# One reciprocal and one spread for all heads of a wide attention, and a new order of steps, in a two-sample decoder kernel

## Chip, cores and metric

One Trainium2 chip, 8 cores. Each core runs the same program on its own 2 of the 16 samples; there is no traffic between cores. The time is the device time of the slowest core, in microseconds (us).

## What is computed

For each sample, rows x of 128 tokens by 256 features pass through a pre-norm decoder in float32:

```
x = x + self_attention(layernorm(x))              # 16 heads of 16, causal
x = x + cross_attention(layernorm(x), ctx)        # 16 heads of 16, with biases
x = x + ffn(layernorm(x)), where ffn is, twice:
    q, k, v = shift_token(x) @ wqkv               # 8 heads of 64
    q, k    = l2norm, scale, rotary_xpos
    x = x + softmax(causal(8 q k^T)) v @ wo       # local attention, window 128 = one block
    h = layernorm(shift_token(x)) @ w1 + b1; a, g = split(h)
    x = x + (a * gelu(g)) @ w2 + b2               # hidden width 682
```

## The kernel before

The two samples of a core are independent. The program is cut into named steps, and one table, `ORDER`, lists the steps of both samples (`0:` and `1:`). Every engine walks the table in that order and issues those steps that it has a part in. So the table alone sets each engine's queue: an engine that waits for one sample's step holds back everything behind it, the other sample's steps too. Semaphores carry all dependences.

The phases are SELF and CROSS (the "wide" attentions), LOCAL0 and LOCAL1, each local one followed by its MLP. A sample has 4 PSUM banks.

- Wide attention. TensorE makes the scores of 4 quads of 4 heads (L672). For each quad j: VectorE takes the negated maximum (`quad_max`, L893), ScalarE does 4 exponentials, each with its row sum through the accumulator (`exponentials`, L1054, into `rsum[j]`), TensorE transposes the 4 blocks (L696), VectorE copies them out (`read_pT`, L912). The rest is the inverse row sums: VectorE takes the reciprocal of 4 sums of the quad (`reciprocals`, L906), GpSimd copies each value over its head's 16 columns (`spread_shares`, L1126, 128x64 for a quad), and once the 4 quads are spread TensorE transposes the 128x256 `share` (L705) and ScalarE copies it out (`read_shares`, L1071). `attend` (L717) multiplies the transposed probabilities by the values, `read_outputs` (L919) multiplies that by the transposed shares, and the output projection (L744) and `add_back` (L938) follow.
- Local attention. The heads are projected in two groups (L752), squared (ScalarE, L1075), summed (L943, L946), rotated (L953, L959, L964), the keys normalised (L971) after GpSimd's power -1/2 (L1169), transposed (L767) and copied out (L1083). Then the same softmax steps run on 2 groups of 4 heads: L684, L896 and L900, L1054, L696, L1065, L906, L1126 (here 128x256 for a group, 64 columns for a head), L705, L1071, L728, L919.
- The layer norm is `statistics` (VectorE, L835 to L840), `deviations` (GpSimd, L1115), `normalise` (VectorE, L862). `transpose rows` is L575 and its copies are L1016 and L1020, L1021. The MLP is L778, L792, ScalarE's gelu L1092, L988, L801. A table load of ScalarE is at L1097.

In what follows s0 and s1 are samples 0 and 1, and q0 to q3 the quads.

## Time and profile before

| | us |
|---|---|
| median of 3 runs | 149.02 |
| lowest and highest | 148.34, 150.96 |
| the profiled execution's own time | 148.38 |
| its span on the slowest core (core 5) | 146.8 |
| spans of all 8 cores | 145.9 to 146.8 |
| TensorE busy (share of the span) | 131.4 (89%) |
| VectorE, ScalarE, GpSimd busy | 93.1, 77.4, 38.7 |

The span runs from the first to the last instruction of a core; 1.6 us of the execution's own time lie around it. A core's trace lists each instruction with its start, duration, engine, line, operation, written and read buffers, and, in square brackets, how long its engine stood idle before it and what ended that. A float32 matmul appears as two records, so 4 transposes are listed as 8 or, merged with a gap in the records, as x4. The four banks of a sample read as "pair" in all rows.

### The profile page before, as it was taken

The numbers are of one execution on the slowest core, as the hardware profiler recorded it, in microseconds if no ns is written. First come the engines' busy times: TensorE is split into PE (matmuls) and PEld (weight loads), VectorE is DVE, ScalarE is ACT, GpSimd is POOL, SyncE is SP. The second block draws the span as 40 slices with busy tenths as digits, with TensorE's granted clock in tenths as the row PEclk, the third lists the DMA queues.
The fourth block names the chain that finished last, engine by engine and source line by source line (L and its number), as shares of the span: only waits on it lengthen the run. The fifth ranks groups of instructions, "written<-read, shape, count | busy, mean of one in ns | idle before, by whom it ended". The sixth has DMA issues, their size and how long they took to land.

```text
span 146.8 us, 3455 instructions; the slowest of 8 cores (145.9 to 146.8 us)
## 1 busy us (share of the span) xinstructions
PE 131.4 (89%) x980; PEld 102.5 (70%) x980; DVE 93.1 (63%) x248; ACT 77.4 (53%) x291; POOL 38.7 (26%) x77
## 2 busy tenths in 40 slices
PE   5998889999687699699998899999999998899992
PEld 4575756866475487484775798999685676699991
DVE  0333678796888659978855555339769864655332
ACT  3112899723948821458787422332488978521430
POOL 6110012120157304606602030007305702450000
PEclk9999999999999999999999999999999999999999
DMA  3798899999994000000000000000000000000002
GB/s 68 154 316 225 231 297 225 294 290 369 339 307 154 4 0 0 4 0 0 0 4 0 2 0 0 4 0 0 2 4 0 0 2 0 4 0 0 0 4 71
DMA packets 6721, 12.40 MB, mean 84 GB/s; under 512 B 1756, under 2 KB 5552, under 8 KB 6192
## 3 DMA queue, kind: packets, MB, share of 16 engines
q1 hardware_dynamic: 6272, 12.06, 27.2%
q10 hardware_dynamic: 432, 0.13, 0.5%
q8 instruction: 9, 0.15, 0.4%
q14 instruction: 8, 0.07, 0.2%
HBM read 11.92 MB, written 0.26 MB: 83 GB/s over the span
## 4 chain that ended last, share of the span: by engine, by line
PE 59%; ACT 12%; DVE 10%; issue 9%; DMA 4%; POOL 3%; SPq 1%; DVEq 1%; ACTq 0%; POOLq 0%
PE pair L792 13%; PE pair L752 10%; ACT probs L1054 9%; PE pair L801 7%; PE pair L744 5%; DMA X<-in_x 4%; PE pair L696 3%; PE pair L717 3%; PE pair L684 3%; PE pair L728 2%; PE pair L672 2%; PE pair L582 2%; PE pair L705 2%; PE pair L767 2%; POOL rn L1169 2%
## 5 line engine op out<-in xcount | busy, mean ns | idle before, releaser
L1054 ACT ACTIVATE probs<-pair,negmax 128x128 f32<-128x128 f32 x64 | 22.6, 395 | 6.2 <-DVE negmax L893 6.2
L752 PE MATMUL pair<-w_qkv,xL 128*128 128x256 f32 (+1 forms) x80 | 23.0, 426 | 0.1
L792 PEld LDWEIGHTS pair<-hT,w 128*128 128x128 f32 (+1 forms) x176 | 21.9, 190 | 0.7
L792 PE MATMUL pair<-hT,w 128*128 128x128 f32 (+1 forms) x176 | 22.4, 275 | 0.0
L1169 POOL TENSOR_TENSOR rn<-ss,minus_half 128x8 f32<-128x8 f32 x8 | 14.2, 1772 | 29.0 <-DVE ss L946 29.0
L1092 ACT ACTIVATE gate<-pair,b 128x128 f32<-128x128 f32 (+1 forms) x24 | 8.7, 367 | 21.4 <-PE pair L792 21.4
L752 PEld LDWEIGHTS pair<-w_qkv,xL 128*128 128x128 f32 x80 | 14.3, 190 | 4.0 <-issue 2.6
L696 PE MATMUL pair<-ident,probs 128*128 128x128 f32 x96 | 14.4, 278 | 2.5 <-ACT probs L1054 2.4
L1126 POOL COPY share<-rec 128x64 f32<-128x64 f32 (+1 forms) x24 | 7.5, 321 | 29.9 <-DVE rec L906 29.9
L1054 ACT ACTIVATE probs<-pair,negmax,rn 128x128 f32<-128x128 f32 x32 | 14.3, 463 | 1.6 <-DVE negmax L900 1.6
L1054 ACT ACTIVATION_READ_ACCUMULATOR probs<-pair,negmax 128x1 f32 x64 | 15.0, 235 | 0.0
L696 PEld LDWEIGHTS pair<-ident,probs 128*128 128x128 f32 x96 | 10.6, 140 | 6.1 <-issue 5.5
L1115 POOL TENSOR_TENSOR rstd<-vare,minus_half 128x1 f32<-128x1 f32 x10 | 5.5, 547 | 30.7 <-DVE vare L840 30.7
L988 DVE SCALAR_TENSOR_TENSOR heads_T<-pair,b,gate 128x128 f32<-128x128 f32 x20 | 6.9, 348 | 10.1 <-ACT gate L1092 9.9
L893 DVE TENSOR_REDUCE negmax<-pair 128x4 f32<-128x512 f32 x16 | 10.4, 684 | 4.3 <-PE pair L672 4.3
L801 PE MATMUL pair<-w,heads_T 128*128 128x256 f32 x40 | 11.7, 385 | 0.0
L912 DVE COPY pT<-pair 128x512 f32<-128x512 f32 x16 | 10.6, 677 | 0.3 <-issue 0.3
L1075 ACT ACTIVATE sq<-pair 128x512 f32<-128x512 f32 x8 | 4.8, 604 | 9.8 <-PE pair L752 9.8
L744 PE MATMUL pair<-wo_loc,oT 128*128 128x256 f32 x32 | 7.9, 389 | 0.0
L943 DVE TENSOR_REDUCE ss<-sq 128x8 f32<-128x512 f32 x8 | 5.5, 682 | 3.0 <-ACT sq L1075 3.0
L801 PEld LDWEIGHTS pair<-w,heads_T 128*128 128x128 f32 x40 | 6.5, 191 | 0.5
L1054 ACT ACTIVATION_READ_ACCUMULATOR probs<-pair,negmax,rn 128x1 f32 x32 | 6.7, 209 | 0.0
(110 smaller groups left out, 230.2 us busy)
## 6 DMA issues: line engine op xcount, KB each, us to landing
w_qkv<-in_w_qkv SPq DMA_DIRECT2D x2, 1536.0 KB, 14.0
w<-in_w SPq DMA_DIRECT2D x2, 1386.0 KB, 13.7
w<-in_w SPq DMA_DIRECT2D x2, 640.0 KB
wo_loc<-in_wo_loc SPq DMA_DIRECT2D x2, 512.0 KB, 13.2
w_self<-in_w_self SPq DMA_DIRECT2D x3, 256.0 KB, 6.3
w_cross<-in_w_cross SPq DMA_DIRECT2D x1, 768.0 KB, 7.1
X<-in_x SPq DMA_DIRECT2D x2, 128.0 KB, 4.6
C<-in_ctx SPq DMA_DIRECT2D x2, 128.0 KB, 6.2
```

Of the source, the lines that this page charges most:

```text
L696: last = pe.transpose(to, m.probs[j][:, h, :], ident[:])
L744: last = pe.matmul(m.B[PROJ_BANK[phase]][:, 0:D], m.oT[:, t, :], w[:, t, :], start=t == 0, stop=t == tiles - 1)
L752: last = pe.matmul(bank[:, at:at + width], m.xL[:, k, :], w_qkv[l][:, k, col:col + width], start=k == 0, stop=k == KT - 1)
L792: last = pe.matmul(bank[0:n, at:at + P], w_1[l][:, k, col:col + n], m.hT[:, k, :], start=k == 0, stop=k == KT - 1)
L801: last = pe.matmul(m.B[2][:, 0:D], m.hid[f], w_2[l][:, f, :], start=f == 0, stop=f == FT - 1)
L893: dve.tensor_reduce(m.negmax[j][:], m.B[j].rearrange("p (h c) -> p h c", h=QUAD), AX.X, ALU.max, negate=True).then_inc(m.s_negmax_ready, 1)
L912: dve.tensor_copy(m.pT[j][:].rearrange("p h c -> p (h c)"), m.B[j]).then_inc(m.s_pT_ready[j], 1)
L988: dve.scalar_tensor_tensor(m.hid[f][0:nf, :], bank[0:nf, 0:P], b_1[0:nf, l, 0, f:f + 1], m.gate[f % 3][0:nf, :], ALU.add, ALU.mult).then_i ...
L1054: last = act.activation(m.probs[j][:, h, :], block, ACT.Exp, scale=scale, bias=m.negmax[j][:, h:h + 1], accum_out=m.rsum[j][:, h:h + 1])
L1092: act.activation(m.gate[f % 3][0:nf, :], bank[rows, at:at + P], ACT.Gelu, bias=b_1[rows, l, 1, f:f + 1]).then_inc(m.s_gate_ready, 1)
L1126: pool.tensor_copy(to, rec).then_inc(m.s_spread, 1)
L1169: pool.tensor_tensor(m.rn[:, g].rearrange("p w h -> p (w h)"), m.ss[:, g].rearrange("p w h -> p (w h)"), minus_half[:], ALU.pow).then_inc( ...
```

## The change

Three things.

1. Row sums and their reciprocals are kept in one 128x16 tile per sample, in the order of the heads. In a wide attention VectorE takes one reciprocal of 128x16 once all 4 quads have their sums, and GpSimd makes one copy of 128x256 from it. Before there were 4 reciprocals of 128x4 and 4 copies of 128x64.
2. In a local attention there is still one reciprocal (128x4) and one GpSimd copy (128x256) per group; the copy's source is now in head order, so that source and target are walked in the same order. TensorE still gets its shares by transposing the `share` tile against the identity, as before.
3. `ORDER` is rewritten nearly throughout.

```diff
-            def reciprocals(m, phase, j):
-                dve.wait_ge(m.s_probs_ready, BEFORE[phase] + j + 1)
-                dve.reciprocal(m.rec[j][:], m.rsum[j][:]).then_inc(m.s_rec_ready, 1)
+            def reciprocals(m, phase, g=0):
+                quads, at, n = (QUAD, 0, 2 * HEADS) if phase <= CROSS else (g + 1, g * QUAD, QUAD)
+                dve.wait_ge(m.s_probs_ready, BEFORE[phase] + quads)
+                dve.reciprocal(m.rec[:, at:at + n], m.rsum[:, at:at + n]).then_inc(m.s_rec_ready, 1)
...
-            def spread_shares(m, phase, j):
-
-                pool.wait_ge(m.s_rec_ready, BEFORE[phase] + j + 1)
-                if phase <= CROSS:
-                    to = m.share[:, 0:D].rearrange("p (t i e d) -> p i t e d", t=KT, i=QUAD, e=2)[:, j]
-                    rec = m.rec[j][:].rearrange("p (t e) -> p t e", t=KT).unsqueeze(3).broadcast_to([P, KT, 2, QK_DIM])
-                else:
-                    to = m.share[:, j * HALF:(j + 1) * HALF].rearrange("p (u j d) -> p j u d", u=PAIRS, j=2)
-                    rec = m.rec[j][:].rearrange("p (j u) -> p j u", j=2).unsqueeze(3).broadcast_to([P, 2, PAIRS, DH])
-                pool.tensor_copy(to, rec).then_inc(m.s_spread, 1)
+            def spread_shares(m, phase, g=0):
+                n, at = (2 * HEADS, 0) if phase <= CROSS else (QUAD, g * QUAD)
+                pool.wait_ge(m.s_rec_ready, SHARES_BEFORE[phase] + g + 1)
+                pool.tensor_copy(m.share[:, g * D:(g + 1) * D].rearrange("p (h d) -> p h d", h=n),
+                                 m.rec[:, at:at + n].unsqueeze(2).broadcast_to([P, n, D // n])).then_inc(m.s_spread, 1)
...
-                                          bias=m.negmax[j][:, h:h + 1], accum_out=m.rsum[j][:, h:h + 1])
+                                          bias=m.negmax[j][:, h:h + 1], accum_out=m.rsum[:, at:at + 1])
...
-                pe.wait_ge(m.s_spread, BEFORE[phase] + (QUAD if phase <= CROSS else g + 1))
+                pe.wait_ge(m.s_spread, SHARES_BEFORE[phase] + g + 1)
...
-0: exponentials 0 1, row sums 0 0, transposes 0 0, spread shares 0 0
...
+0: row sums 0, transposes 0 3, read transposes 0 2, spread shares 0, read transposes 0 1, transpose shares 0
```

In the new program these lines are numbered 11 to 18 lower: L744 is L731 there, L752 is L739, L1054 is L1043.

The order of TensorE between the shares of the self attention and the first cross scores, before (pair_0 is s0, pair_1 is s1):

```order
L575 MATMUL pair_0<-ident,xn 128x128 x2
L705 MATMUL pair_1<-ident,share 128x128 x2
L582 MATMUL pair_0<-xT,w_cross 128x128 x4
L717 MATMUL pair_1<-pT_1,V 32x128 x16
L672 MATMUL pair_0<-wide,qT 128x256 x8
L582 MATMUL pair_1<-cT,w_cross 128x128 x4
L744 MATMUL pair_1<-wo_self,oT 128x256 x2
```

and now:

```order
L692 MATMUL pair_1<-ident,share 128x128 x2
L611 MATMUL pair_0<-wo_cross,b_v 128x256 x2
L569 MATMUL pair_1<-cT,w_cross 128x128 x4
L562 MATMUL pair_0<-ident,xn 128x128 x2
L704 MATMUL pair_1<-pT_1,V 32x128 x16
L569 MATMUL pair_0<-xT,w_cross 128x128 x4
L731 MATMUL pair_1<-wo_self,oT 128x256 x2
L659 MATMUL pair_0<-wide,qT 128x256 x8
```

The context keys and the output projection of s1 have moved ahead of s0's cross scores.

TensorE at the end of the cross attentions and the start of LOCAL0's projections, before:

```order
L705 MATMUL pair_0<-ident,share 128x128 x2
L717 MATMUL pair_0<-pT_0,Vc 32x128 x16
L744 MATMUL pair_0<-wo_cross,oT 128x256 x2
L696 MATMUL pair_1<-ident,probs_1 128x128 x12
L575 MATMUL pair_0<-ident,Y 128x128 x2
L696 MATMUL pair_1<-ident,probs_1 128x128 x4
L752 MATMUL pair_0<-w_qkv,xL 128x256 x4
L705 MATMUL pair_1<-ident,share 128x128 x2
L717 MATMUL pair_1<-pT_1,Vc 32x128 x16
L752 MATMUL pair_0<-w_qkv,xL 128x256 x4
L744 MATMUL pair_1<-wo_cross,oT 128x256 x2
L752 MATMUL pair_0<-w_qkv,xL 128x512 x2
```

and now:

```order
L692 MATMUL pair_0<-ident,share 128x128 x2
L704 MATMUL pair_0<-pT_0,Vc 32x128 x16
L683 MATMUL pair_1<-ident,probs_1 128x128 x8
L731 MATMUL pair_0<-wo_cross,oT 128x256 x2
L683 MATMUL pair_1<-ident,probs_1 128x128 x4
L692 MATMUL pair_1<-ident,share 128x128 x2
L704 MATMUL pair_1<-pT_1,Vc 32x128 x16
L562 MATMUL pair_0<-ident,Y 128x128 x2
L731 MATMUL pair_1<-wo_cross,oT 128x256 x2
L739 MATMUL pair_0<-w_qkv,xL 128x256 x8
L562 MATMUL pair_1<-ident,Y 128x128 x2
L739 MATMUL pair_0<-w_qkv,xL 128x512 x2
```

All of s1's cross attention now stands ahead of s0's head projections, which come in one piece.

ScalarE in LOCAL0's softmax, before (heads_T: the transposed heads; Vl: the values; pT: the transposed probabilities):

```order
L1083 COPY heads_T<-pair_0 128x512
L1054 ACTIVATE probs_0,rsum_0<-pair_0,negmax_0,rn 128x128 x4
L1075 ACTIVATE sq<-pair_1 128x512
L1065 COPY pT_0<-pair_0 128x512
L1054 ACTIVATE probs_0,rsum_0<-pair_0,negmax_0,rn 128x128 x4
L1083 COPY heads_T<-pair_1 128x512
L1079 COPY Vl<-pair_1 128x512
L1065 COPY pT_0<-pair_0 128x512
L1071 COPY scale<-pair_0 128x256
L1083 COPY heads_T<-pair_1 128x512
L1071 COPY scale<-pair_0 128x256
L1054 ACTIVATE probs_1,rsum_1<-pair_1,negmax_1,rn 128x128 x8
```

and now:

```order
L1072 COPY heads_T<-pair_0 128x512
L1043 ACTIVATE probs_0,rsum<-pair_0,negmax_0,rn 128x128 x4
L1072 COPY heads_T<-pair_1 128x512
L1054 COPY pT_0<-pair_0 128x512
L1068 COPY Vl<-pair_1 128x512
L1043 ACTIVATE probs_0,rsum<-pair_0,negmax_0,rn 128x128 x4
L1060 COPY scale<-pair_0 128x256
L1072 COPY heads_T<-pair_1 128x512
L1054 COPY pT_0<-pair_0 128x512
L1043 ACTIVATE probs_1,rsum<-pair_1,negmax_1,rn 128x128 x4
L1060 COPY scale<-pair_0 128x256
L1043 ACTIVATE probs_1,rsum<-pair_1,negmax_1,rn 128x128 x4
```

The squares of s1's second group have moved ahead of the first exponentials, and s0's second share copy stands between s1's two groups.

## Rows read from the trace of the kernel before

**Rows 1.** Busy time by stretch: PE, PEld, DVE, ACT, POOL, clock, DMA share, GB/s.
```profile
12.00:36.00 24.00, 22.04 (x219) 17.09 (x220) 16.93 (x41) 14.64 (x77) 2.87 (x11) 1.00 0.92 273
36.00:54.00 18.00, 14.05 (x134) 10.29 (x136) 14.08 (x38) 12.90 (x70) 6.96 (x24) 1.00 0.52 177
54.00:84.00 30.00, 27.24 (x196) 19.57 (x187) 22.50 (x59) 17.85 (x55) 10.00 (x10) 1.00 0.01 1
84.00:106.00 22.00, 22.00 (x148) 19.18 (x147) 12.84 (x35) 6.82 (x19) 4.86 (x5) 1.00 0.00 1
106.00:128.00 22.00, 20.54 (x146) 14.86 (x146) 15.78 (x42) 17.76 (x54) 8.38 (x10) 1.00 0.01 2
128.00:144.00 16.00, 16.00 (x119) 14.88 (x117) 6.87 (x22) 4.50 (x13) 2.00 (x3) 1.00 0.00 1
```
**Rows 2.** Groups of instructions by shape: the reciprocals and the spreads.
```profile
L1126 POOL COPY share<-rec 128x256 f32<-128x256 f32 x8 | 3.9, 481 | 12.6 <-DVE rec L906 12.6
L1126 POOL COPY share<-rec 128x64 f32<-128x64 f32 x16 | 3.7, 241 | 17.4 <-DVE rec L906 17.3
L906 DVE RECIPROCAL rec<-rsum 128x4 f32<-128x4 f32 x24 | 3.8, 168 | 2.8 <-ACT probs L1054 2.6
```
**Rows 3.** Who waited for whom, TensorE's waits for the spread.
```profile
PE pair L705 <- POOL share L1126: 0.4, 2, 0.2
```
**Rows 4.** Timeline, 30 to 51 us: s0's cross attention begins, ScalarE's exponentials.
```profile
30.18 0.41 PE L575 MATMUL pair<-ident,xn 128*128 128x128 f32 x2
...
31.19 1.13 PE L582 MATMUL pair<-xT,w_cross 128*128 128x128 f32 x8
...
32.30 1.08 PE L717 MATMUL pair<-pT,V 128*32 128x128 f32 x32
...
33.53 1.15 PE L672 MATMUL pair<-wide,qT 32*128 32x256 f32 x16
...
35.52 0.37 ACT L1054 ACTIVATE probs<-pair,negmax 128x128 f32<-128x128 f32 x1 [3.76 <-DVE negmax L893]
36.74 0.42 DVE L938 TENSOR_TENSOR X<-pair,X 128x256 f32<-128x256 f32 x1
...
39.64 0.50 ACT L1026 COPY Vc<-pair 128x128 f32<-128x128 f32 x2
...
50.29 0.29 ACT L1054 ACTIVATION_READ_ACCUMULATOR probs<-pair,negmax 128x1 f32 x1
```
**Rows 5.** Timeline, 45 to 58 us: both samples leave the cross attention.
```profile
47.41 0.42 DVE L938 TENSOR_TENSOR X<-pair,XB 128x256 f32<-128x256 f32 x1 [0.23 <-PE pair L744]
...
51.41 1.96 PE L752 MATMUL pair<-w_qkv,xL 128*128 128x256 f32 x8
...
57.57 0.42 DVE L938 TENSOR_TENSOR X<-pair,XB 128x256 f32<-128x256 f32 x1
```
**Rows 6.** Timeline, 65 to 84 us: LOCAL0's softmax, up to the first MLP matmul.
```profile
65.02 0.48 ACT L1054 ACTIVATE probs<-pair,negmax,rn 128x128 f32<-128x128 f32 x1
...
68.59 0.69 DVE L943 TENSOR_REDUCE ss<-sq 128x8 f32<-128x512 f32 x1
...
72.21 0.43 DVE L971 TENSOR_TENSOR wide<-wide,rn 128x256 f32<-128x256 f32 x1
...
78.27 0.20 ACT L1054 ACTIVATION_READ_ACCUMULATOR probs<-pair,negmax,rn 128x1 f32 x1
...
83.82 1.05 PE L792 MATMUL pair<-hT,w 128*128 128x128 f32 x8
```
**Rows 7.** Timeline, 122 to 129 us: the same two last points of LOCAL1.
```profile
122.86 0.20 ACT L1054 ACTIVATION_READ_ACCUMULATOR probs<-pair,negmax,rn 128x1 f32 x1
...
128.37 1.05 PE L792 MATMUL pair<-hT,w 128*128 128x128 f32 x8
```
**Rows 8.** Timeline: a spread beside VectorE work on SBUF operands.
```profile
115.94 0.69 DVE L964 TENSOR_TENSOR wide<-wide 128x512 f32<-128x512 f32 x1
...
116.05 0.83 POOL L1126 COPY share<-rec 128x256 f32<-128x256 f32 x1
```

More of the change, by code:

```diff
@@ L223 @@
-0: attend 2 0
-1: read heads 0 0, local values 0, add heads 0 1
-0: transposes 2 1
-1: mask 2 0
-0: row sums 2 1, read transposes 2 1
-1: normalise keys 0 1, scores 2 0
-0: spread shares 2 1, read shares 2 0
-1: transpose heads 0 1, maximum 2 0
+1: read outputs 1
+0: normalise 2, transpose rows 2
+1: output projection 1
+0: read rows 2, project heads 0 0
+1: add 1, statistics 2
+0: project heads 0 1
+1: deviations 2
+0: squares 0 0
+1: normalise 2
+0: sums 0 0
+1: transpose rows 2
+0: project values 0, rotate 0 0
@@ L312 @@
[L312 to L328 removed]
+0: sums 1 1, read heads 1 0
```

396 lines of the change are left out of this document (189 added, 207 removed).

## The prediction

> **What bounds the kernel now.** The page's totals come first: TensorE is busy for 131.4 of 146.8 us, VectorE for 93.1, ScalarE for 77.4. So TensorE bounds the kernel, and since no matmul is removed, the change can only give back time in which TensorE stands idle. The second view is the busy time by stretch, which says where that is. The reader is to see three kinds of stretch [rows 1]. From 84 to 106 and from 128 to 144 us (the MLPs) TensorE is busy all the time: nothing to win. From 12 to 36 it misses 2.0 us, from 36 to 54 4.0, from 54 to 84 2.8, from 106 to 128 1.5: 10.1 us in all, at the full granted clock (1.00). The rest of its idle time is the start, until the first input lands, and the last sum with its output. Third, the waits [rows 3]: TensorE waits only 0.4 us in all for spread shares, the thing that the edit touches. Last the timelines: the cross attentions' exponentials run from 35.52 to 50.58 on ScalarE [rows 4], 15.1 us for 8 quads of 1.4, so some 4 us of that stretch are other work and waiting. So what counts is when each softmax starts and whether ScalarE and VectorE run through.
>
> **The edit of the shares.** VectorE loses 16 reciprocals of 0.168 us and gains 4, so 12 x 0.168 = 2.0 us; GpSimd loses 16 copies of 0.241 and gains 4 of 128x256, which take 0.481 on average in the local attentions, 3.9 - 1.9 = 2.0 us [rows 2]. The price is on the chain after the last exponential of a wide attention: the copy is 0.24 longer than a quad's. Beside that run the last probability copies of VectorE, of 128x512, which the attention also needs, so I put this at 0; without that cover it costs 4 x 0.24 = 1.0 us. The reciprocal of 128x16 is not in the trace: below, the 128x4 one with 0.168; above, keys of 128x256 with 0.43 [rows 6]; I take 0.2, since 16 columns are nearer to 4, and 4 of them move nothing. The 2.0 us of VectorE are worth at most 2.0 and at least 0, because VectorE idles 7.1 us of the 24 before 36 and is tight only later; what they give is in the walk below.
>
> Of the copies of the local attentions, 0.481 on average, one stands out: at 116.05 a spread took 0.83 us, beside VectorE's sum of two SBUF operands that began at 115.94 [rows 8]. By the Trainium skill ("SBUF — State Buffer", section "SBUF: two separate sides") VectorE with two SBUF inputs and a GpSimd operation that reads SBUF lock each other out of a shared port pair for a whole instruction; the trace agrees with that row. By it each of the four local spreads that meets such a sum costs some 0.4 us more; it is a rival below.
>
> **The new order, worked through** with the trace's durations (a hand-over between engines 0.1 to 0.15 us).
>
> Self attention: the same to 0.15 us. s1's keys come one maximum and one copy later on VectorE, but their wait is covered by s1's values and masks on TensorE, and s0's addition stays where it was.
>
> Start of the cross attention. TensorE now does s1's context keys (1.1 us) ahead of s0's `transpose rows`: it starts at 31.4, not at 30.18 [rows 4]. Behind its 0.41 come attend s1 (1.08), the cross queries (1.1) and, new here, s1's output projection, four passes of 256 columns and again some 1.0 [rows 4]; then s0's scores, at 35.0 against 33.53. VectorE first finishes s1's addition and statistics, so the first maximum ends at 37.1 and the first exponential starts at 37.2, against 35.52: 1.7 us late. What is bought: s1's addition at 35.05 instead of 36.74 [rows 4], so that s1's scores are ready at 42.05, before s0's exponentials end.
>
> ScalarE then runs through. Three quads took 35.52 to 39.64, 1.37 each [rows 4]. 8 x 1.38 = 11.0, with a row copy 0.37, the values 0.47 and a share copy 0.38 makes 12.3: it ends at 49.5 against 50.58. Gain 1.1 us.
>
> End of the cross attention. s0's share copy now stands behind s1's third quad: 48.1, then multiply, project: s0's addition at 50.0 against 47.41, 2.6 late. s1 follows at 54.85 against 57.57, 2.7 early [rows 5]. But TensorE, which had s0's head projections at 51.41, now comes to them at 54.7, behind s1's output projection. In the meantime it idles for about 1.0 us at 52.3 and more before. It then has 7 us in one piece.
>
> LOCAL0. s1's rows are normalised at 57.35, and from there VectorE never stops: one group's sum of squares, rotation, addition and keys took 68.59 to 72.64 with another group's keys (0.43) among them, and 0.17 of waiting for its own result, which the new order fills: 3.45 [rows 6]. Four of them, two maxima with their scaling (0.95 each) and a reciprocal (0.17) are 15.9, so the last keys end at 73.2 against 72.64: 0.6 late, since none of the 12 reciprocals saved lies here. ScalarE has s0's first exponentials at 68.2 instead of 65.02, since the first maximum stands behind two rotations. From there it is the tight one: 4 local quads of 1.75 are 7.0, two head copies, two probability copies and the values (5 x 0.585) 2.9, two share copies 0.76, and 0.4 of waits, as VectorE's second maximum is late: 79.3 against 78.47 [rows 6]. On TensorE part of that lies beside its own work, and the first MLP matmul follows at 84.55 against 83.82: 0.75 us late.
>
> MLP 0 holds the same matmuls, back to back: 0.75 stays. LOCAL1 starts s0's scores before s1's heads, so its first exponentials come more than 1 us earlier, but the second group has to wait for s1's heads and their copies, and ScalarE ends at 123.2, as before (123.06) [rows 7]. At its end the first half of s1's output projection, 0.9 us, now lies in a wait of TensorE, ahead of the MLP's transposes; half of that counts, -0.5: the first MLP matmul at 128.6 against 128.37. The last 16 us are full of TensorE work and end alike.
>
> **Sum.** +0.75 - 0.5 = +0.25 us; the gain of 1.1 at 49.5 is spent by the order after it. My walk rounds each hand-over upward, and it has about ten on its chain, 0.04 each: -0.4. On the profiled execution's 148.38 that is 148.2. The median of the runs, 149.02, is 0.64 above that execution; I add half of it: 148.5.
>
> **Rivals.**
> A. The lead survives. VectorE's 2.0 us come off inside LOCAL0 and the cross attention, where it is busy for 14.1 of 18 and 22.5 of 30 us, and the 1.1 us at 49.5 stays. For: all idle time of TensorE between 36 and 84, 6.8 us, hangs on such chains; against: the 1.1 was followed by an empty TensorE. 149.02 - 3.1 = 145.9.
> B. ScalarE's queue in LOCAL0 and LOCAL1 makes it slower. A head or probability copy that is just missed stands behind a whole quad of exponentials (1.75 us), and s1's heads wait for it. Place: the copies between s0's first and second group. It decides once s0's second group starts later than 73 us. One such miss in each layer is 3.5 us, on top of 148.5: 152.0. For: the first exponentials of LOCAL0 are 3.2 us late already; against: VectorE feeds both.
> C. Spreads meet two-operand sums. 4 to 8 local copies 0.4 us longer, on the path in half of them: +1.2, 149.7. In TensorE's waits such a copy has cost 0.2 at the most [rows 3]. By the skill's rule of the shared port pair these are the ones that lose.
> D. The change doesn't do what it says. Its words name stationary columns of step zero on TensorE for the local attentions; the code still has GpSimd's copy, and the instruction order holds all 8 of them. If TensorE had taken them, GpSimd would lose another 3.9 us [rows 2] and each share would come 0.5 us earlier, on the path in two of them: 147.5. I give that nothing, since the code is there to read; it only means that no gain comes from there.
>
> **How the numbers follow.** The forecast, 148.5, has 0.58; A 0.24; B 0.10; C 0.08; D 0. A measurement of this kernel can tell about 2%, 3.0 us: faster than 146.0, slower than 152.0. Half of A and 0.02 of the forecast lie below: 0.14. Half of B and 0.01 of C lie above: 0.06. The rest, 0.80, is within 2%. The range reaches nearly to A's 145.9 below and above over C to the start of B: 146.0 to 150.8; the unknown costs (1.0 for the copies, 0.5 for the walk) are inside.
>
> **What would show it.** Right: the exponentials of the cross attentions in one piece, ending near 49.5; s1's last head keys of LOCAL0 near 73.2; s0's head projections at 54 to 55; TensorE full in both MLPs with the first matmuls near 84.6 and 128.6. Wrong: the first MLP matmul before 82.8 (A) or after 86 (B); spreads of 0.8 us followed by waiting transposes of shares (C); a wait of TensorE for the 128x256 spread in a wide attention, which would undo my zero for it.

## The result

Before 148.97 us (15 runs, 148.15 to 165.88), changed 150.33 us (15 runs, 149.44 to 153.78): ratio 1.0094, 95% interval 1.0069 to 1.0119. The changed kernel is 1.4 us slower, less than 2%, and more than the measurement's spread. The forecast was 148.5, no change.

The profiled execution took 150.45 us, its longest span 148.9 (core 2). Two cores show a granted clock of 0.989, the other six 0.998 or more. In what follows I compare cores at full clock, that is 0.998 or more: six cores of the changed kernel with a median span of 147.6, eight of the kernel before with 146.35. So about 1.25 us are the program's own.

Busy time by stretch on core 1 of the changed kernel, columns as in [rows 1]:

```profile
12.00:36.00 24.00, 22.74 (x223) 17.61 (x221) 17.78 (x40) 13.99 (x75) 2.62 (x5) 1.00 0.85 237
36.00:54.00 18.00, 12.61 (x139) 9.54 (x140) 12.88 (x28) 12.91 (x71) 4.82 (x16) 1.00 0.64 218
54.00:84.00 30.00, 27.51 (x175) 19.02 (x174) 22.00 (x59) 17.81 (x54) 9.69 (x10) 1.00 0.00 1
84.00:106.00 22.00, 21.48 (x152) 19.43 (x152) 12.18 (x35) 8.64 (x22) 4.67 (x5) 1.00 0.01 1
106.00:128.00 22.00, 21.02 (x141) 14.60 (x140) 15.22 (x42) 16.05 (x50) 6.24 (x8) 1.00 0.01 2
128.00:144.00 16.00, 15.68 (x116) 14.32 (x115) 7.11 (x23) 4.50 (x13) 3.39 (x5) 1.00 0.00 1
```

Against [rows 1], TensorE has 0.7 us more in the first stretch and 1.4 less from 36 to 54. A table of stretches can't say more here, for a few missing matmul records weigh as much as the differences. What can is the distance between instructions that both programs have. Timeline of core 1, changed kernel, 35 to 72 us, for [rows 4, 5]:

```profile
35.92 0.37 ACT L1043 ACTIVATE probs<-pair,negmax 128x128 f32<-128x128 f32 x1 [4.68 <-DVE negmax L880]
...
48.71 0.42 DVE L926 TENSOR_TENSOR X<-pair,XB 128x256 f32<-128x256 f32 x1
...
52.33 0.41 PE L562 MATMUL pair<-ident,Y 128*128 128x128 f32 x2 [1.34 <-DVE Y L849]
...
53.51 2.79 PE L739 MATMUL pair<-w_qkv,xL 128*128 128x256 f32 x12
...
53.84 0.42 DVE L926 TENSOR_TENSOR X<-pair,XB 128x256 f32<-128x256 f32 x1 [1.66 <-PE pair L731]
...
56.15 0.41 DVE L849 TENSOR_SCALAR Y<-X,mv,rstd 128x256 f32<-128x256 f32 x1 [0.80 <-POOL rstd L1104]
56.63 0.69 DVE L931 TENSOR_REDUCE ss<-sq 128x8 f32<-128x512 f32 x1
...
71.42 0.43 DVE L959 TENSOR_TENSOR wide<-wide,rn 128x256 f32<-128x256 f32 x1 [0.17 <-DVE wide L952]
```

s0's cross sum is late and s1's early, as forecast; TensorE waits 1.34 us for s0's normalised rows; s0's head projections begin at 53.51. s1's rows are normalised at 56.56, s0's sum of squares follows at once, and the last keys begin at 71.42. In TensorE's waits for the spread the changed kernel has 0.9 us, against 0.4 in [rows 3]; all three lie in the wide attentions (core 1):

```profile
PE pair L692 <- POOL share L1109: 0.9, 3, 0.4
```

The table gives, for cores at full clock, the distance from one marked instruction to the next, worked out from the timelines of each trace. It is the median over the cores; behind the first row nearly all agree within 0.1. The first row depends on when the first input lands: it spreads from 26.2 to 27.3 over the cores of the kernel before, so its differences say nothing. "Sum of squares" is s0's first L943 (L931 in the new program) of LOCAL0.

| from ... to | before | edit alone (e4) | changed |
|---|---|---|---|
| start to s0's self sum | 26.80 | 26.55 | 26.63 |
| to s0's first LOCAL0 sum of squares | 26.89 | 27.18 | 30.00 |
| to the end of the last LOCAL0 exponential | 24.24 | 24.14 | 21.57 |
| to the first MLP0 matmul | 5.34 | 5.07 | 5.61 |
| to the end of the last LOCAL1 exponential | 39.25 | 39.27 | 39.08 |
| to the first MLP1 matmul | 5.31 | 5.81 | 5.66 |
| to the last sum | 15.96 | 15.96 | 16.54 |

Within that first row, from s0's first self exponential to its self sum, it is 12.21 us before, 12.02 with the edit alone and 12.20 in the changed kernel. Counted from that exponential, the changed kernel loses 0.7 us up to the first MLP0 matmul (-0.01 + 3.11 - 2.67 + 0.27), gains 0.17, loses 0.35 at the end of LOCAL1 and 0.58 in the last MLP: 1.46 in all (129.20 before, 130.66 now). The last MLP on core 1, in the timeline from 128.5 us (for [rows 7]):

```profile
128.55 1.13 PE L779 MATMUL pair<-hT,w 128*128 128x128 f32 x8
...
131.71 0.56 POOL L1104 TENSOR_TENSOR rstd<-vare,minus_half 128x1 f32<-128x1 f32 x1 [5.48 <-DVE vare L827]
...
132.40 0.37 ACT L1081 ACTIVATE gate<-pair,b 128x128 f32<-128x128 f32 x1 [1.14 <-PE pair L779]
132.87 0.35 DVE L976 SCALAR_TENSOR_TENSOR heads_T<-pair,b,gate 128x128 f32<-128x128 f32 x1 [1.00 <-ACT gate L1081]
...
133.10 0.72 POOL L1135 TENSOR_TENSOR XB<-XB,X 128x256 f32<-128x256 f32 x1
133.14 0.77 DVE L849 TENSOR_SCALAR xn<-Y,mv,rstd 128x128 f32<-128x128 f32 x1
...
133.83 0.40 DVE L849 TENSOR_SCALAR xn<-pair,mv,rstd 128x128 f32<-128x128 f32 x1
...
134.38 0.41 PE L765 MATMUL pair<-ident,xn 128*128 128x128 f32 x2 [0.32 <-DVE xn L849]
```

s1's inverse deviation is there at 132.3, but VectorE stands with s0's third gated product (L976) until the gate has come, and only then normalises. That takes 0.77 us instead of 0.35, beside GpSimd's sum XB. In the kernel before, s1's normalisation stood ahead of that product, and s0's met the sum. Timeline of core 1 before, end of LOCAL1:

```profile
124.65 0.73 POOL L1148 TENSOR_TENSOR XB<-Y,b 128x256 f32<-128x256 f32 x1
124.89 0.57 DVE L862 TENSOR_SCALAR xn<-Y,mv,rstd 128x128 f32<-128x128 f32 x1
```

The edit of the shares itself, by shape, for [rows 2] (core 1):

```profile
L1109 POOL COPY share<-rec 128x256 f32<-128x256 f32 x12 | 5.0, 418 | 41.6 <-DVE rec L894 41.6
L894 DVE RECIPROCAL rec<-rsum 128x4 f32<-128x4 f32 x8 | 1.4, 173 | 1.7 <-ACT probs L1043 1.7
L894 DVE RECIPROCAL rec<-rsum 128x16 f32<-128x16 f32 x4 | 1.0, 245 | 0.0
```

The 12 spreads take 0.42 on average, with one of 0.63; the reciprocal of 128x16 takes 0.245.

On cores 2 and 3 the granted clock falls to half (1.2 GHz) behind the wait of 1.34 us. Core 2, columns as above:

```profile
52.00:53.00 1.00, 0.56 (x3) 0.57 (x4) 0.29 (x1) 0.00 (x0) 0.00 (x0) 0.77 0.00 0
53.00:54.00 1.00, 1.00 (x4) 0.82 (x3) 0.00 (x0) 0.43 (x2) 0.00 (x0) 0.50 0.00 0
54.00:55.00 1.00, 1.00 (x4) 0.73 (x4) 0.10 (x1) 0.00 (x0) 0.00 (x0) 0.50 0.00 0
55.00:56.00 1.00, 1.00 (x4) 0.82 (x3) 0.79 (x3) 0.00 (x0) 0.00 (x0) 0.53 0.00 0
```

That core's span is 1.3 us longer than core 1's. Of the 15 runs 10 have a core with a clock of 0.988 or 0.989, and their median is 150.55; the other 5 have 149.57. The kernel before isn't free of such cores. Its runs beside this result have no clocks on record, but those beside the experiments e13 to e16, on another chip, have 12 cores of 152 at 0.989 or less, with a median of 149.06 and of 148.38 in the 10 runs without one; beside e17 and e18 it is 6 of 72, 148.52 and 148.31. The changed kernel's 15 runs have 15 of 120. So both medians hold some of this, and it needn't be added to the 1.46 us of the program.

### The profile page after: what moved, and what is told of

Read it like the earlier page. It is cut to its first block, busy times and chain, and to the rows that moved or that the text cites. A ratio compares the mean times of both kernels' runs of the same rounds, so it can differ in the third digit from the quotient of the medians.

```text
span 148.9 us, 3407 instructions; the slowest of 8 cores (147.2 to 148.9 us)
## 1 busy us (share of the span) xinstructions
PE 132.4 (89%) x980; PEld 102.8 (69%) x980; DVE 91.7 (62%) x236; ACT 76.8 (52%) x291; POOL 35.6 (24%) x65
## 4 chain that ended last, share of the span: by engine, by line
PE 60%; ACT 12%; DVE 9%; issue 8%; DMA 6%; SPq 3%; POOL 1%; DVEq 0%; ACTq 0%; POOLq 0%
PE pair L739 15%; PE pair L779 13%; ACT probs L1043 10%; PE pair L788 7%; PE pair L731 7%; DMA b_cols<-in_b_cols 6%; PE pair L683 4%; PE pair L671 2%; PE pair L569 2%; DVE negmax L880 2%; PE pair L754 1%; PE pair L704 1%; DVE bn L822 1%; PE pair L562 1%; PE pair L692 1%
## 5 line engine op out<-in xcount | busy, mean ns | idle before, releaser
L1043 ACT ACTIVATE probs<-pair,negmax 128x128 f32<-128x128 f32 x64 | 22.8, 441 | 6.6 <-DVE negmax L880 6.6
L739 PE MATMUL pair<-w_qkv,xL 128*128 128x256 f32 (+1 forms) x80 | 23.1, 435 | 0.0
L1153 POOL TENSOR_TENSOR rn<-ss,minus_half 128x8 f32<-128x8 f32 x8 | 13.6, 1703 | 25.5 <-DVE ss L934 25.5
L739 PEld LDWEIGHTS pair<-w_qkv,xL 128*128 128x128 f32 x80 | 15.2, 198 | 4.3 <-issue 2.4
L1043 ACT ACTIVATION_READ_ACCUMULATOR probs<-pair,negmax 128x1 f32 x64 | 17.9, 280 | 0.0
L1109 POOL COPY share<-rec 128x256 f32<-128x256 f32 x12 | 5.0, 420 | 41.5 <-DVE rec L894 41.5
L1043 ACT ACTIVATE probs<-pair,negmax,rn 128x128 f32<-128x128 f32 x32 | 14.3, 467 | 0.3 <-DVE negmax L887 0.3
L976 DVE SCALAR_TENSOR_TENSOR heads_T<-pair,b,gate 128x128 f32<-128x128 f32 x20 | 6.9, 349 | 12.1 <-ACT gate L1081 12.0
L880 DVE TENSOR_REDUCE negmax<-pair 128x4 f32<-128x512 f32 x16 | 10.2, 684 | 4.4 <-PE pair L659 4.4
L731 PE MATMUL pair<-wo_loc,oT 128*128 128x256 f32 x32 | 8.7, 394 | 0.8 <-DVE oT L907 0.8
L883 DVE TENSOR_REDUCE negmax<-pair 128x4 f32<-128x512 f32 x8 | 5.5, 682 | 2.8 <-PE pair L671 2.8
L731 PEld LDWEIGHTS pair<-wo_loc,oT 128*128 128x128 f32 x32 | 5.4, 189 | 2.3 <-issue 1.6
```

Of the source, the lines that this page charges most:

```text
L731: last = pe.matmul(m.B[PROJ_BANK[phase]][:, 0:D], m.oT[:, t, :], w[:, t, :], start=t == 0, stop=t == tiles - 1)
L739: last = pe.matmul(bank[:, at:at + width], m.xL[:, k, :], w_qkv[l][:, k, col:col + width], start=k == 0, stop=k == KT - 1)
L880: dve.tensor_reduce(m.negmax[j][:], m.B[j].rearrange("p (h c) -> p h c", h=QUAD), AX.X, ALU.max, negate=True).then_inc(m.s_negmax_ready, 1)
L883: dve.tensor_reduce(m.negmax[j][:].rearrange("p (j u) -> p j u", j=2), group_blocks(m, j), AX.X, ALU.max, negate=True).then_inc(m.s_negmax ...
L976: dve.scalar_tensor_tensor(m.hid[f][0:nf, :], bank[0:nf, 0:P], b_1[0:nf, l, 0, f:f + 1], m.gate[f % 3][0:nf, :], ALU.add, ALU.mult).then_i ...
L1043: last = act.activation(m.probs[j][:, h, :], block, ACT.Exp, scale=scale, bias=m.negmax[j][:, h:h + 1], accum_out=m.rsum[:, at:at + 1])
```

## The experiments

The theories, as they stood. T: the loss is in the last MLP. G: TensorE's idle stretch at 51 us lets the clock fall (the expectations call it C). S: LOCAL0 hangs on s0's start. P: a GpSimd sum beside a normalisation. F: a pause that belongs to a place in VectorE's list.

Each ratio is to the kernel before on the same chip. On some chips the granted clock was lower from about 90 us on in part of the cores, and the kernel before had lowered clocks there too; e5 to e12, on two such chips, have no ratio. So I read distances on cores that are at full clock in the segment in question. A "span at full clock" is the median over all such cores of all runs of a kernel; for the kernel before it is 146.3 to 146.4. A distance "behind the self sum" is counted from the start of s0's self sum.

**The old order in the last MLP.** Two runs of one kernel.

```diff
-0: first layer 1 3, add bias 3, gates 1 2, gated 1 2, second layer 1 1
+0: first layer 1 3, gates 1 2
 1: normalise 4
+0: gated 1 2, second layer 1 1, gates 1 3
...
```

> The changed kernel with one stretch of the order taken back: the steps of the last MLP, from the first layer's first tile on (and the two bias additions of that stretch), stand as before the change. Theory T (the loss on undisturbed cores sits in the last MLP, where the second sample's normalise waits behind a gate on VectorE): the undisturbed cores' spans fall by 0.7 to 1.1 us, from 147.6 to about 146.7, and the time from 150.3 to about 149.4, ratio to before 1.002 to 1.005, with the clock falls of the cross attention's end still there on one or two cores. Rival D (the loss was built up ahead of the last MLP, in the cross and local attentions): less than 0.3 us changes, ratio 1.008 or more.

> The same kernel as in e1_tail, once more, since its profile showed the clock at half nearly throughout and can't be compared: the changed kernel with the last MLP's steps in the order of before. Theory T: undisturbed spans 146.5 to 146.9, that is 0.7 to 1.1 us under e5_after's, and the ratio 0.005 to 0.007 under e5_after's. Rival D: spans within 0.3 us of e5_after's.

The ratio to before is 1.0064 (1.0030 to 1.0097) in the first. Its trace has seven cores at a clock of 0.57, so its distances can't be compared. In the second the last MLP takes 16.03 us, nearly as in the old order (15.96) and not 16.54, so T holds for the place. But the spans at full clock were to fall by 0.7 or more and are still 147.6, for the first MLP1 matmul now comes 5.98 behind the last exponential instead of 5.66. The old table has GpSimd's bias sum of s0 earlier, and it now meets s0's normalisation, which takes 0.67 instead of 0.35: 0.3 of the 0.5 us gained are taken back at another place.

**The idle stretch filled, or shortened.**

```diff
-0: normalise 2, transpose rows 2
+0: normalise 2, warming 3, transpose rows 2
```

> The changed kernel with 3 matmuls of 128x256 on zeros put into TensorE's queue between the second sample's cross attention and the first sample's row transposes, where TensorE stands idle for 1.34 us; nothing waits for them. Theory C (that gap is what lets the clock fall to 1.2 GHz for 3 us on some cores): no core's mean granted clock is 0.989 any more, undisturbed spans stay at 147.6, and the slowest core comes down by 0.5 to 1.0 us, time 149.4 to 149.8, ratio 1.003 to 1.007. Rival (the falls come from elsewhere or by chance): clocks of 0.989 stay on one or two cores and the ratio stays at 1.009; if the matmuls delay the transposes, it is higher.

```diff
-0: normalise 2, transpose rows 2
+0: normalise 2
 1: output projection 1
+0: transpose rows 2
```

> The changed kernel with one step moved: the second sample's cross output projection stands ahead of the first sample's row transposes, so it fills part of the 1.34 us gap with work. Theory C and T: the longest idle stretch there falls to some 0.7 us, the second sample's addition comes 0.9 us earlier (52.9 instead of 53.8), the clock falls become rare; the head projections start 0.2 us later at most. Time 149.2 to 149.9, ratio 1.002 to 1.006. Rival: the head projections, which wait for the first sample's rows, set the pace, and nothing but the clock changes: spans of undisturbed cores stay within 0.2 us of 147.6.

The ratios are 1.0012 (0.9983 to 1.0041) and 1.0016 (0.9987 to 1.0046), but on a chip where the kernel before had a median of 150.28, with 108 of its 280 cores at clocks of 0.989 or less, so they can't be set against 1.0094. The spans at full clock are 147.8 and 147.6: filling the gap doesn't shorten the program. With the swap s1's cross sum comes 0.9 us sooner, and the last LOCAL0 exponential only 0.2. In the traces no core of either fell to half the clock at 52 us. Over all runs 8 and 10 of 96 cores are at 0.989 or less, where e1, on the same chip and with the gap, has 49 of 96 and is 0.8 us slower. But the edit alone, which has no such gap, has 51 of 96 there. So what lowered the clock on that chip isn't settled by these runs, and theory G isn't either.

**The edit of the shares alone**, in the order of before (each wide attention's first three reciprocals and spreads dropped, the last ones made whole).

```diff
...
-0: row sums 0 2
...
-0: spread shares 0 2, row sums 0 3, transposes 0 3, read transposes 0 2, spread shares 0 3, pad
+0: row sums 0, transposes 0 3, read transposes 0 2, spread shares 0, pad
```

> The order of before, with the edit of the shares alone: one reciprocal of 128x16 and one spread of 128x256 for a wide attention, each placed where the last quad's stood. Theory (the edit is free and hidden): within 0.3 us of before, ratio 0.998 to 1.002; VectorE 1.5 to 2.0 us less busy. Rival S (the longer copy lies on the chain after the last exponential): slower by 0.2 to 0.24 us for each of the 4 attentions, ratio 1.003 to 1.007. Rival V (VectorE's saved time counts): faster by 0.5 us or more, ratio under 0.997.

The ratio is 1.0002 (0.9964 to 1.0041), the span at full clock 146.7 against 146.4. By the table it gains 0.2 ahead of the self sum, 0.1 in LOCAL0 and 0.27 behind it, and loses 0.3 up to the sum of squares and 0.5 at the end of LOCAL1: 0.25 in all. In the 0.5 lies a pause of VectorE with no wait on record (core 5; "issue" is time in which the engine waited for nothing that the profile shows):

```profile
122.79 0.18 DVE L904 RECIPROCAL rec<-rsum 128x4 f32<-128x4 f32 x1 [0.67 <-ACT probs L1053]
123.31 0.29 DVE L832 BATCH_NORM_STATS2 bn<-Y 128x6 f32<-128x128 f32 x1 [0.34 <-issue]
```

**The changed kernel again, and two more edits beside it.**

> The changed kernel as it is, as the yardstick of its call. All theories: ratio to before as measured, 1.007 to 1.012; undisturbed cores' spans 147.6.

The segments of LOCAL0 and behind repeat within 0.02 us on cores at full clock, on another chip (span 147.6).

Tail and swap together:

> e6_tail's order of the last MLP and e3_swap's output projection ahead of the row transposes, together. If the two losses are separate they add: undisturbed spans 146.5 to 146.9, no clock of 0.989 from the end of the cross attention, ratio to before 0.996 to 1.002. If the swap only hid what the tail then shows, the ratio equals e6_tail's.

The last MLP takes 16.03 us, the stretch ahead of it 5.98, and the span at full clock is 147.3, not the 146.5 to 146.9 that I expected: the two small gains add, no more.

s1's last normalisation ahead of s0's third gated product, nothing else:

```diff
-0: first layer 1 3, add bias 3, gates 1 2, gated 1 2, second layer 1 1
+0: first layer 1 3, add bias 3, gates 1 2
 1: normalise 4
-0: gates 1 3, second layer 1 2, gated 1 3
+0: gated 1 2, second layer 1 1, gates 1 3, second layer 1 2, gated 1 3
```

> The changed kernel with one step moved in the last MLP: VectorE's normalise of the second sample ahead of the first sample's third gated product, as before the change, the bias additions where the change has them. Theory T1 (that place alone is the loss): the first piece of the normalise starts at 132.3 instead of 133.14, and the spans fall as in e6_tail, by 0.7 us or more. Rival P (GpSimd's bias additions beside it are part of it: the same piece took 0.77 us beside one of them, and 0.35 before): spans fall by only 0.3 to 0.5 us, and the piece still takes 0.6 us or more.

The last MLP takes 16.40 us. Counted from its first matmul the normalisation starts 0.8 us sooner. It still takes 0.67, for it still runs beside the sum (core 1, VectorE):

```profile
132.03 0.67 DVE L849 TENSOR_SCALAR xn<-Y,mv,rstd 128x128 f32<-128x128 f32 x1 [0.51 <-POOL rstd L1104]
```

**GpSimd's sums held back.** The edit above, s0's `add bias 3` moved behind `transpose hidden 1`, and a wait:

```diff
+                if l == DEPTH - 1:
+                    pool.wait_ge(m.s_h_bank, DEPTH)
                 pool.tensor_tensor(m.YB[:], m.Y[:], b_2[:, l, :], ALU.add).then_inc(m.s_yb_ready, 1)
```

> The changed kernel with s1's last normalisation ahead of s0's third gated product on VectorE, and GpSimd's bias sums of the last MLP made to wait until the hidden transposes of the same sample are done, so that they no longer run beside a normalisation. Theory P (a normalisation of 0.35 us takes 0.67 to 0.77 when GpSimd's sum of two SBUF operands runs beside it, and the rest of the last MLP's 0.58 is the wait behind the gated product): both pieces take 0.35 and 0.41, and the last MLP, first matmul to last sum, takes 15.9 to 16.05 against 16.54; undisturbed span 147.0. Rival (the loss is in TensorE's own order of the two layers): still 16.3 or more.

> The kernel with the last MLP's bias sums held back once more, for its end lay under a lower granted clock in the first run. At full clock theory P has the first MLP1 matmul 5.66 us behind the last exponential and the last MLP at 15.9 to 16.15 us against 16.54; undisturbed span 147.0 to 147.2. Rival: 16.3 or more. The idle stretch of TensorE at 51 us is as in the changed kernel: on some cores the clock falls to 0.5 behind it.

In the first run the last MLP lay under a lower clock on all cores (16.40 to 17.6). In the second (core 1):

```profile
131.82 0.35 DVE L848 TENSOR_SCALAR xn<-Y,mv,rstd 128x128 f32<-128x128 f32 x1 [0.51 <-POOL rstd L1103]
132.08 0.40 DVE L848 TENSOR_SCALAR xn<-pair,mv,rstd 128x128 f32<-128x128 f32 x1
```

The last MLP takes 16.08 us against 16.54, the span at full clock is 147.2, the ratio 1.0055 (1.0018 to 1.0092). P holds: of the 0.58, 0.46 come back, about 0.14 by the order (e8) and 0.32 by taking the sum away from the normalisation. The remaining 0.12 I haven't traced. By the Trainium skill ("SBUF — State Buffer", section "SBUF: two separate sides") a `tensor_scalar` on VectorE can enter a mode in which it locks the port pair that GpSimd reads through, and then one of the two stands for the other's whole instruction. The traces agree in the direction: the piece that reads SBUF takes 0.35 alone and 0.56 to 0.78 when it starts behind the sum, the piece that reads PSUM 0.40 either way. They don't agree in the length. In all traces but e1's there are 128 such pieces, which start 0.03 to 0.25 us behind the sum. Each ends 0.80 to 0.82 behind the sum's start, as if it were held for the first 0.46 us of the sum; held for the sum's whole 0.72 it would end at 1.07. And 128 pieces that start 0.49 to 0.51 behind a sum take 0.35. The measurement decides: only a start in the first half of the sum costs anything.

**The old order with the same wait:**

> The order of before with one reciprocal and spread per wide attention, and the same waits of GpSimd's bias sums in the last MLP. Theory P: the first normalised piece of s0 takes 0.35 instead of 0.66, so the first MLP1 matmul follows the last LOCAL1 exponential after 5.5 us against 5.81; the last MLP stays at 15.9 to 16.0. A 0.34 us pause of VectorE that belongs to no wait stays where it is. Undisturbed span 146.2 to 146.4, same as the kernel before within 0.3%. Rival (no effect of GpSimd's sums): 5.81 stays.

The first MLP1 matmul follows after 5.49 us on most cores (5.81 without the wait), as expected. The last MLP lay under a lower clock on all cores (17.1 to 17.6), so it can't be compared. The pause of 0.34 is there, at the same instruction.

**Which half of the new order costs.** First the new cross attention with the old rest, then the other way round, both with the edit of the shares and joined at s0's `read rows 2`. The diffs are against the changed kernel and against e4:

```diff
-0: read rows 2, project heads 0 0
-1: add 1, statistics 2
-0: project heads 0 1
...
+0: read rows 2, project heads 0 0, squares 0 0, sums 0 0, project heads 0 1, norms 0 0, rotate 0 0, squares 0 1, add heads 0 0, project values 0
+1: add 1
+0: normalise keys 0 0
```

> The new order up to s1's cross output projection, then the order of before (with one reciprocal and spread per wide attention) for all that follows. From s0's self-attention sum to the last LOCAL0 exponential a core at full clock takes 51.1 us in the kernel before, 51.3 with the edit of the shares alone, 51.6 in the changed kernel, though s1's cross sum comes 3.0 us earlier there. Theory S (the lead is lost because LOCAL0's chain starts with s0's head projections, and the new cross order makes these 2.1 us late): the old LOCAL0 order can't give it back, so 51.3 to 52.5 here. Rival A (the new LOCAL0 order eats the lead): 48.3 to 49.5 here, and the whole 2 to 3 us faster. From the first MLP1 matmul to the last sum 15.96, as before.

```diff
+1: transposes 1 3, read transposes 1 1, read transposes 1 2, row sums 1, spread shares 1, read transposes 1 3, transpose shares 1, read shares 1, attend 1, read outputs 1, output projection 1
 0: read rows 2, project heads 0 0
+1: add 1, statistics 2
+0: project heads 0 1
...
```

> The other half: the order of before through the cross attentions, the new one from s0's LOCAL0 rows on. Theory S: s0's head projections are back at 24.6 us behind its self sum (new order: 26.9), and the new LOCAL0 order, which starts with s0, ends its last exponential 51.0 to 51.8 behind that sum, for s1 now comes 3 us later and is what LOCAL0 ends with. Rival A (the new LOCAL0 order costs by itself): 53 to 54. From there the segments of the changed kernel: 19.7 for MLP0, 5.7 from the last LOCAL1 exponential to the first MLP1 matmul, 16.5 from there to the last sum.

In the first, s0's sum of squares comes 29.56 us behind its self sum, and the last exponential 23.69 after it, 53.25 in all. That is later than I had allowed (52.5). It doesn't put Rival A out, for the join gives s1's lead away: s1's addition now stands on VectorE behind s0's rotations, and its cross sum comes 32.6 us behind the self sum, against 27.2 in the changed kernel and 30.3 before (core 3):

```profile
52.84 1.09 PE L736 MATMUL pair<-wo_cross,oT 128*128 128x256 f32 x4
...
58.92 0.69 DVE L957 TENSOR_TENSOR wide<-wide 128x512 f32<-128x512 f32 x1
59.53 0.42 DVE L931 TENSOR_TENSOR X<-pair,XB 128x256 f32<-128x256 f32 x1
```

The second isn't the test I meant: in the new table s1's output projection stands ahead of s0's head projections, so these waited for all of s1's cross attention, and the sum of squares came at 33.5 or later. But from it to the last exponential it is 21.57 again. TensorE waited 1.72 to 1.75 us for s1's spread there, and on all 8 cores the clock fell to half, here core 3:

```profile
53.00:54.00 1.00, 1.00 (x32) 0.92 (x24) 0.00 (x0) 0.51 (x3) 0.00 (x0) 0.65 0.00 0
54.00:55.00 1.00, 0.37 (x8) 0.00 (x0) 0.42 (x1) 0.00 (x0) 0.00 (x0) 0.50 0.00 0
```

**s0 pulled out of the cross attention earlier.**

```diff
-1: read transposes 1 0, exponentials 1 2
-0: rotary factors, attend 1
+1: read transposes 1 0
+0: rotary factors, attend 1, read shares 1
+1: exponentials 1 2, maximum 1 3, transposes 1 1
...
```

> The changed kernel, in which s0 leaves the cross attention earlier: its share copy on ScalarE ahead of s1's third quad of exponentials, its output projection ahead of s1's third transposes, its addition, statistics and normalisation ahead of what they stood behind. Theory S (LOCAL0 hangs on s0's head projections): s0's cross sum comes 21.0 us behind its self sum instead of 22.1, its head projections some 1.6 us earlier, and the last LOCAL0 exponential 50.0 to 50.7 instead of 51.6; the undisturbed span 146.1 to 147.0 instead of 147.6. The idle 1.34 us of TensorE at 51 us is gone, and no core falls to half the clock at 52 us. Rival (LOCAL0's length is set by s1 or by ScalarE's own queue): 51.4 to 51.6, span 147.6.

> The same with the last MLP of the earlier experiment: s1's last normalisation ahead of s0's third gated product, GpSimd's bias sums held back until the hidden transposes. Theories S and P together: LOCAL0 as in the run above and the last MLP 16.05 to 16.2 us instead of 16.54: undisturbed span 145.7 to 146.5, level with or 0.5 us under the kernel before (146.4). Rival: 147.2.

Both expectations missed: the ratios are 1.046 (1.037 to 1.055) and 1.040 (1.032 to 1.048). s0's cross sum came 0.5 us sooner, 21.55 behind the self sum. But I had put s1's reciprocal behind s0's addition and statistics and one more probability copy; s1's spread came late (TensorE waited 2.19 us for it), and so s1's cross sum. VectorE, which walks the table in order, stood at that sum, with s0's sum of squares behind it (core 0):

```profile
56.55 0.42 DVE L924 TENSOR_TENSOR X<-pair,XB 128x256 f32<-128x256 f32 x1 [3.55 <-PE pair L729]
...
59.34 0.69 DVE L929 TENSOR_REDUCE ss<-sq 128x8 f32<-128x512 f32 x1
```

From 59.34 the last exponential follows after 21.57 us once more. The last MLP of the second takes 16.09, as in e16.

**The pause of VectorE.** The kernel of e4 with as many small instructions at the start as the edit takes out:

```diff
             dve.memset(warm[:], 0.0).then_inc(warm_set, 1)
+            for i in range(12):
+                dve.wait_ge(warm_set, 1)
+                dve.memset(filler[:, i:i + 1], 0.0)
```

> The edit of the shares in the old order, and 12 pairs of a wait and a 128x1 memset at the start of VectorE's queue, where VectorE waits for the input anyway: as many instructions as the edit takes out. The edit alone has a pause of 0.34 us of VectorE ahead of s0's last statistics (123.3 us), for which no wait is on record; the kernel before has one of 0.33 at 21.8 us. Theory F (the pause belongs to a place in the engine's list of instructions): it is gone at 123.3 and the first MLP1 matmul follows the last LOCAL1 exponential after 5.3 to 5.4 us instead of 5.81. Rival (it belongs to the statistics and what they read): 5.81 stays, with the pause at the same instruction.

The pause is gone from the statistics (core 2), and the first MLP1 matmul follows after 5.30 instead of 5.81. The span at full clock is 146.4, the ratio 1.0006 (0.9966 to 1.0046). The gain of 0.27 behind LOCAL0 is gone as well (5.34). From the first exponential to the last sum it is 129.2 us, as before the change: the edit by itself costs nothing.

```profile
123.09 0.29 DVE L833 BATCH_NORM_STATS2 bn<-Y 128x6 f32<-128x128 f32 x1
```

**Both at once: s0's early start and the new LOCAL0.** The old order up to s0's first keys, the new one through LOCAL0's exponentials, the old one from there, with the held-back sums; the second run has the 12 pairs too. The diff is against e12:

```diff
 0: normalise keys 0 0
-1: statistics 2
-0: transpose heads 0 0, local values 0, sums 0 1
+1: statistics 2, deviations 2, normalise 2, transpose rows 2, read rows 2, project heads 0 0
+0: sums 0 1, norms 0 1
...
```

> The edit of the shares, in the order of before through the cross attentions and s0's first head group, the new order from s1's LOCAL0 statistics to its last exponentials, the order of before again from there, with GpSimd's bias sums of the last MLP held back. Theory S, in the form that the runs have given it (with the new LOCAL0 order the last exponential lies 21.57 us behind s0's first sum of squares, whenever that is; with the old order 23.7 to 24.3 us): s0's first sum of squares at 27.2 us behind its self sum as in the old order, so the last exponential at 49.0 to 50.2 instead of 51.2 to 51.6, for s1 comes later here; from there the segments of the old order, 5.1 + 39.3 + 5.5 + 16.0; undisturbed span 144.8 to 146.0 against 146.4. Rival (s1, whose cross sum is 3.4 us later than in the new order, takes over as the start of the chain): 51.3 or more, span 146.4 or more.

> The same with 12 pairs of a wait and a 128x1 memset at the start of VectorE's queue, as many instructions as the edit takes out. Theory F: VectorE's pause of 0.34 us, if it lies on the path near 123 us in the run above, lies elsewhere here, and the first MLP1 matmul follows the last LOCAL1 exponential 0.2 to 0.5 us sooner; otherwise level with the run above.

The rival was right. The sum of squares is at 27.2, but the last exponential only at 53.5, 26.28 later, and the ratios are 1.0268 (1.022 to 1.0316) and 1.0307 (1.024 to 1.0374). In the new LOCAL0, s0's second group stands behind s1's statistics, rows and first group on every engine. In the old cross order s1's cross sum is at 57.30 on this core, and all of it waits (core 0):

```profile
60.30 0.41 PE L557 MATMUL pair<-ident,Y 128*128 128x128 f32 x2 [1.46 <-DVE Y L844]
...
64.19 0.69 DVE L936 TENSOR_TENSOR wide<-pair,rots 128x512 f32<-128x512 f32 x1 [1.81 <-ACT sq L1059]
```

F held again. In e17 the pause (0.34) is at 126.12, ahead of the same statistics; in e18 it is at 83.46 (0.35), ahead of a normalisation of the first MLP. That MLP's first matmul comes 0.35 later (6.39 against 6.04), while the first MLP1 matmul comes 0.25 to 0.4 sooner (5.08). The pause has moved; it is not won.

## Why the prediction was wrong

It had the lead of the cross attentions spent in LOCAL0, as it was, and 148.5 us where 150.33 came. Three terms of its sum failed: the last MLP at nothing, -0.5 at the end of LOCAL1, and -0.4 for rounding.

- **The sum.** Forecast: +0.75 - 0.5 + 0 for the last 16 us, and -0.4 for rounding, -0.15 in all. Measured at full clock, in the same order: +0.70, +0.18 and +0.58 by the table's rows, and nothing for the rounding. That is 1.46, where the medians differ by 1.36.
- **"The last 16 us are full of TensorE work and end alike": failed, 0.58 us.** I read TensorE's busy time and left VectorE's order out. A stretch in which TensorE misses nothing has no room for a move that makes it wait, and s1's normalisation had moved behind an instruction that waits for ScalarE. e8 and e16 show both parts: 0.14 for the place and 0.32 for GpSimd's sum beside it, which the prediction didn't consider for the MLPs.
- **"Half of that counts, -0.5" at the end of LOCAL1: failed by 0.7.** The half projection in TensorE's wait was there (1.10 us at 126.13). But s0's sum Y, on which the next layer norm hangs, starts 0.1 us behind the end of the last exponentials, at 122.98 on core 1, where it started 1.1 ahead of it before (121.56, exponentials to 122.66): s0's second half of the output projection stands later in the new table. Other work hides most of that 1.2. From the last exponential to the MLP it is +0.35, against -0.17 gained ahead of it. The rows (VectorE, core 1, before and now):

```profile
121.56 0.42 DVE L938 TENSOR_TENSOR Y<-pair,Y 128x256 f32<-128x256 f32 x1 [0.89 <-PE pair L744]
...
122.93 0.29 DVE L835 BATCH_NORM_STATS2 bn<-Y 128x6 f32<-128x128 f32 x1
```

```profile
122.98 0.42 DVE L926 TENSOR_TENSOR Y<-pair,Y 128x256 f32<-128x256 f32 x1 [1.27 <-PE pair L731]
...
124.47 0.29 DVE L822 BATCH_NORM_STATS2 bn<-Y 128x6 f32<-128x128 f32 x1 [0.98 <-PE pair L760]
```

No run puts the old order back in LOCAL1 alone, so this cause is read from the rows and not tested.
- **"My walk rounds each hand-over upward, and it has about ten on its chain, 0.04 each: -0.4": failed.** At the first MLP0 matmul +0.70 stood against the forecast's +0.75, so 0.05 of it was there.
- **The cross attentions: right in kind, mis-sized.** Behind s0's self sum, the first exponential comes 1.0 us later than before, not 1.7; exponentials end 1.9 earlier, not 1.1; s0's sum 1.9 late (forecast 2.6), s1's 3.1 early (2.7). All of it better by 0.4 to 0.8 than I had it, and LOCAL0 swallowed that too.
- **LOCAL0 spends the lead: right.** From s1's normalised rows to the end of the last keys VectorE takes 15.3 us and waits for nothing but its own results, where the forecast had 15.9. In ten different kernels with the new LOCAL0 order the last exponential comes 21.57 us behind s0's first sum of squares, whether that is 29.8 or 35.8 us behind the self sum. In all of them this sum stands behind s1's addition on VectorE, so it starts when both samples are there: in e13 s1 was the late one, while in e3 s1 came 0.9 sooner and the sum of squares only 0.2, for s0's heads then set it. The old order needs 24.2 and starts at 26.9. The new one is 2.7 us shorter and starts 3.1 later, and e17 shows that these belong together, for the new one needs s1's rows first.
- **The spreads, priced at 0:** right for the whole, though the sign that was to undo it did show. TensorE waits for the 128x256 spread of a wide attention three times, 0.37, 0.16 and 0.34 us, and one reciprocal of 128x16 takes 0.245 (I took 0.2). But in the old order the edit costs nothing from the first exponential to the last sum (e15), or 0.25 with the pause where e4 has it.
- **Rivals.** A: the lead was gone. B: no such miss. C came nearest to the time (149.7), but by luck and not for its reason: one of 12 spreads took 0.63. It was VectorE's normalisation that met GpSimd's two-operand sum. D: the code does as it was read.
- The range, 146.0 to 150.8, holds 150.33, and within 2% was given 0.80. It does so because it was wide upward for rivals B and C, not because the sum was near.

The clock is less settled. In the traces, kernels with the wait of 1.34 us at 51 us fell to half there on 7 of 56 cores, and kernels that wait 1.75 or 2.2 us on 20 of 24. Without a wait over 1.1 us near 51 us it was 3 of 72 (two cores of e15, one of e18). Behind waits of 1.3 to 1.5 us at about 60 us (e9, e17, e18) it was 10 of 24. Over all runs the long waits stand out too: on the chip of e13 to e16, e13 and e14 have 20 of 40 and 23 of 32 cores at 0.989 or less. But e16, with the wait of 1.34, has 13 of 96 there, e15 without it 10 of 80, and the kernel before 12 of 152. So long waits make the fall more frequent. That the changed kernel's 1.34 us does isn't shown, and what else decides stays open.

No version here beats the kernel before beyond its measurement. e15 is level with it by the distances. e12 has the shorter way to the last MLP by its wait, and a pause that takes that back. No run has its wait and e15's 12 pairs together.

## What to carry to other kernels

When two samples share in-order queues, a lead of one is worth only what the sample at the head of the next phase's chain gains. Find that chain's first instruction on each engine, and price the move by it. And a phase in which the bounding engine (here TensorE) is full isn't safe from a new order: look there for what was moved behind a waiting instruction on the other engines, and for GpSimd work that now lies beside short VectorE steps on the path.

## What was not expected of the hardware

- VectorE pauses 0.33 to 0.36 us with no wait on record at a fixed place in its list. In four kernels whose list has 236 data instructions (e4, e9, e12, e17), with three different orders, it is ahead of the 204th. The changed kernel has 236 too and shows none: its 204th waits 0.98 us for TensorE at that moment. With 12 pairs of a wait and a memset in front (e18) it is ahead of the 145th of 248, where the kernel before, with 248, has one of 0.18 (and one of 0.33 ahead of its 26th). By the Trainium skill ("Runtime: NRT & Kernel Launch", section "Instruction fetch mechanics") an engine's instructions are refilled in blocks of 256, and the cost of crossing one is mostly hidden; that these pauses are such crossings no run shows, but they move with the list's length, as that would have it. Whether one costs anything depends on what the engine is waiting for there: with the pauses where e4 has them the whole is 0.25 us longer than in e15.
- A normalisation of 128x128 from SBUF takes 0.35 us alone, and 0.56 to 0.78 when it starts within 0.25 us behind the start of a GpSimd sum of two SBUF operands, which takes 0.72 to 0.73 itself. Half a microsecond behind that start it takes 0.35 again. So 0.5 us of distance is enough; the two needn't be kept apart altogether.
- Segments from LOCAL0 on mostly repeat within 0.02 us from core to core and from chip to chip at full clock (the last MLP of the changed kernel: 16.53 to 16.55 on all 8 cores), where whole runs spread by 1%. The start doesn't: it spreads by a microsecond, and now and then a core is 0.3 to 0.8 late in the cross attention. So distances between marked instructions tell apart what run times can't.
